# Five strips of the shared expert, from between the expert blocks to the end of the merge

### What does this kernel compute?

```python
x = x + ga * attention(layernorm(x) * (1 + ca) + sa)
h = layernorm(x) * (1 + cb) + sb
xf = h.reshape(-1, 128)                       # 8192 tokens
top_w, top_i = top_k(xf @ gate_w + gate_b, 2)
combine = (softmax(top_w)[:, :, None] * one_hot(top_i, 8)).sum(axis=1)
for e in range(8):
    out += combine[:, e:e+1] * (gelu(xf @ w1[e] + b1[e]) @ w2[e] + b2[e])
shared = gelu(xf @ ws1 + bs1) @ ws2 + bs2     # hidden size 512
x = x + gb * (out + shared)
```

### What was edited?

The strips 11 to 15 of the shared expert leave `AFTER` and stand at the end of the second half's list in `END`. `AFTER` is empty; the code that reads the tables is as it was. The five strips then run on TensorE, ScalarE and VectorE behind strips 7 to 10, ahead of the first expert block. Of the list, VectorE adds strip 7 between `number` and `place`, and all others behind `place`. No arithmetic is added or dropped, and GpSimd's program stays the same.

```diff
         MIDDLE = {5: 3, 6: 4, 7: 5, 8: 6}
-        END = {4: (0, 1, 2), 8: (7, 8, 9, 10)}
-        AFTER = {3: 11, 10: 12, 17: 13, 24: 14, 31: 15}
+        END = {4: (0, 1, 2), 8: (7, 8, 9, 10, 11, 12, 13, 14, 15)}
+        AFTER = {}
```

### What does the profiler show before the change?

How to read it: one execution, slowest core, us unless ns; L and a number is a source line. 1 busy time by engine, 2 the same in 40 slices (tenths; PEclk the granted TensorE clock), 3 DMA queues, 4 the chain that set the end, 5 groups by cost and what they waited for, 6 DMA issues and landing times.

```text
span 969.6 us, 16093 instructions
## 1 busy us (share of the span) xinstructions
PE 815.3 (84%) x5241; PEld 717.9 (74%) x5241; DVE 661.0 (68%) x1311; ACT 382.1 (39%) x786; POOL 630.7 (65%) x404
## 2 busy tenths in 40 slices
PE   4898999999999995356878787999999979999930
PEld 3787888888888885356466556899998979999830
DVE  4379898989999989254544354466555557777745
ACT  4323324141423100163645532465556436555510
POOL 1979597988879796100067742577777766888850
PEclk9999999999999998587899989999999989999975
DMA  4871010101010000452031121344444254756626
GB/s 166 259 226 25 19 44 1 44 1 43 0 43 22 1 22 1 155 192 97 13 108 50 53 61 34 106 148 133 132 132 151 92 175 149 223 165 214 194 97 198
DMA packets 73436, 96.70 MB, mean 100 GB/s; under 512 B 26432, under 2 KB 47696, under 8 KB 73232
## 3 DMA queue, kind: packets, MB, share of 16 engines
q1 hardware_dynamic: 64272, 77.00, 26.1%
q0 software_dynamic: 9088, 18.76, 5.6%
HBM read 58.20 MB, written 37.52 MB: 99 GB/s over the span
## 4 chain that ended last, share of the span: by engine, by line
PE 21%; POOL 18%; DVE 7%; issue 6%; ACT 3%; DMA 2%; SPq 0%; DVEq 0%; POOLq 0%; ACTq 0%
POOL results_scratch L794 11%; PE ps L878 5%; PE ps L910 4%; POOL slots_scratch L786 4%; PE ps L870 3%; PE ps L859 2%; DMA feed_space<-results_scratch 2%; PE ps L840 2%; PE ps L899 1%; POOL feed_space L809 1%; PE ps L901 1%; PE ps L900 1%; POOL feed_space L806 1%; POOL feed_space L804 1%; DVE feed_x L1072 1%
## 5 line engine op out<-in xcount | busy, mean ns | idle before, releaser
L218 POOL TENSOR_TENSOR attend_qk_prod<-attend_qkv 128x2048 f32<-128x2048 f32 x64 | 235.5, 3707 | 65.6 <-ACT attend_qkv L301 65.6
L552 PE MATMUL ps<-attend_qk_prod,ident 128*128 128x256 f32 x1024 | 229.1, 381 | 0.0
L786 POOL DMA_INDIRECT slots_scratch<-feed_h_rows,feed_slot x128 | 126.0, 984 | 150.2 <-DVE feed_slot L1173 111.8
L552 PEld LDWEIGHTS ps<-attend_qk_prod,ident 128*128 128x128 f32 x1024 | 195.1, 192 | 29.0
L794 POOL DMA_INDIRECT results_scratch<-feed_space,feed_row x156 | 156.0, 1000 | 75.6 <-issue 40.3
L1015 ACT ACTIVATE feed_space<-ps,b 128x256 f32<-128x256 f32 x312 | 123.0, 475 | 146.3 <-PE ps L901 146.1
L899 PE MATMUL ps<-feed_x_high,w_high 128*128 128x256 f32 x312 | 96.4, 309 | 15.3 <-DVE w_low L1189 8.1
L421 DVE TENSOR_REDUCE attend_sums<-attend_pv_prod_dve 128x128 f32<-128x2048 f32 x48 | 107.7, 2269 | 0.0
L414 DVE TENSOR_TENSOR attend_pv_prod_dve<-ps,attend_qkv 128x2048 f32<-128x2048 f32 x48 | 107.1, 2258 | 0.0
L910 PE MATMUL ps<-feed_w,feed_space 128*128 128x128 f32 x768 | 93.8, 276 | 0.0
L910 PEld LDWEIGHTS ps<-feed_w,feed_space 128*128 128x128 f32 x768 | 89.9, 193 | 0.0
(11 more groups left out here) (162 smaller groups left out, 1380.5 us busy)
## 6 DMA issues: line engine op xcount, KB each, us to landing
feed_w<-in_w_parts SPq DMA_DIRECT2D x48, 256.0 KB
slots_scratch<-attend_blank SPq DMA_DIRECT2D x13, 780.0 KB, 10.7
feed_ex<-slots_scratch SPq DMA_DIRECT2D x78, 130.0 KB, 2.9
feed_space<-results_scratch SPq DMA_DIRECT2D x32, 256.0 KB
mod_rows<-in_w_parts SPq DMA_DIRECT2D x30, 256.0 KB, 3.1
attend_x<-in_x SPq DMA_DIRECT2D x8, 512.0 KB, 4.4
o_scratch<-attend_out SPq DMA_DIRECT2D x8, 512.0 KB, 3.4
merged<-in_x SPq DMA_DIRECT2D x8, 512.0 KB, 3.6
```

Of the source, the lines that this page charges most:

```text
L218: nc.gpsimd.tensor_tensor(qk_prod[c % QK_RING][:, :, :, :], q.unsqueeze(3).to_broadcast([P, D, H, H]), kk.unsqueeze(2).to_broadcast([P, D, ...
L552: last = nc.tensor.matmul(score[g][:, j, :], ident[:, :], flat(qk_prod[c % QK_RING][:, d, :, :]), start=d == 0, stop=d == D - 1)
L786: nc.gpsimd.indirect_dma_start(scr["slots"], bass.IndirectOffsetOnAxis(ap=slot[h][:, k, t:t + 1], axis=0), h2_rows[h][:, t, :], None).then ...
```

### What were the times without the change?

| | |
|---|---|
| median of three runs | 974.16 us (964.4 to 976.8) |
| the profiled execution's own time | 971.48 us |
| its span in the trace | 969.6 us |
| TensorE busy | 815.3 us (84%) |
| VectorE busy | 661.0 us (68%) |
| GpSimd busy | 630.7 us (65%) |
| ScalarE busy | 382.1 us (39%) |
| mean granted TensorE clock | 0.936 |

### Did it help?

New time over old: 1.037, so slower.

The changed kernel takes 1008.45 us (median; 1003.64 to 1010.15) against 972.69 us before (four runs of each): a ratio of 1.037, 95% interval 1.029 to 1.045. That is 35.8 us slower. The span of its profiled execution is 1008.3 us.

The account below looks back on a forecast made before the run. The prediction took the second half's start to be bound by the first result's time plus GpSimd's own work. It summed 974 + 36.7 (five strips) - 2.9 (small waits) to about 1008 us, and predicted 1007 us, range 995 to 1016.

Parts of the forecast that it names:

- GpSimd's queue sets the start of the second half, and TensorE has nothing to give it: First half of the experts: the first result's time plus GpSimd's own work, about 157 us at least, sets the second half's start.
- A strip ahead of the first block costs 7.34 us, five cost 36.7 us: TensorE ahead of the first expert block: each strip takes 7.34 us, so five delay the first result by 36.7 us.
- Little of it is hidden by the routing: Strips ahead of the experts: all but the first are added behind the routing, slots out at 585 us; little overlap.
- GpSimd gains back at most 2.9 us: GpSimd in the first half: only its small waits for results after the first, 2.9 us in all, can be recovered.
- The second half keeps its length: Second half of the experts: it keeps its work and order, with no term in the sum.
- The way to the other side, TensorE setting the end 133 us after a later start: First half's end: TensorE sets it, 39 blocks in 133 us; time stays at 973 us; chance of within 2% 0.07.

### Why was the prediction right?

The main cause: the five strips of the shared expert, put ahead of the first expert block, hold that block's result back by 37.2 us. GpSimd has more than a hundred indirect DMAs to issue behind that result before the second half of the experts can start with block 39, and stands idle meanwhile (57.3 us in one piece, 20.1 before). It has no slack later to make it up: from the first result to the last scatter, which brings the second half's rows to their slots, its queue took 158.9 to 162.9 us in the four traces with six scatters ahead of that result, with TensorE full or waiting. With 38 more of the scatters let out during the delay, and the strips still moved, the kernel took 964.0 us instead of 1008.5.

- *GpSimd's queue sets the start of the second half, and TensorE has nothing to give it.* Right. With the five strips left out altogether, and nothing else changed, the kernel took 971.3 us against 973.3. The prediction began with two full engines and then let GpSimd alone set that start. The traces bear out the two: before the change TensorE was busy for 161.5 of the 163 us from the first result to the last scatter and waited only 4.2 us for block 39's load. The schedule was balanced, so taking work off TensorE alone did not help. In the changed kernel VectorE waited 39.8 us (6.5 before) for results to be sent, and TensorE 18.5 us (1.1 before) for VectorE.
- *A strip ahead of the first block costs 7.34 us, five cost 36.7 us.* Right within 1 us, partly by luck: the strips followed each other every 7.25 us, and the way from the first of the second half's scatters to the first expert matmul grew by 36.3 us. The first block then took another 0.9 us to its result (11.35 us, 10.43 before), a term that the prediction doesn't have. Moving only two strips cost 14.7 us (11 to 22).
- *Little of it is hidden by the routing.* Right: the slots were out at 590 us, with six of the list's nine strips still to start on TensorE, and these stand in full ahead of the experts.
- *GpSimd gains back at most 2.9 us.* Right for the change: from the first result to the last scatter it took 160.7 us instead of 162.9, and its waits for later results fell from 2.9 to 0.6 us. The 2.9 us are no firm bound: with the strips left out it took 158.9 us.
- *The second half keeps its length.* Right within 1 us (193.6 and 192.6 us from the start of the last scatter's issue to the end).
- *The way to the other side, TensorE setting the end 133 us after a later start.* It did not happen as the kernel stood, but it is what the kernel does once the queue is short: with 44 instead of six scatters ahead of the first result, TensorE's expert matmuls ran with hardly a wait (2.7 us behind the first one), and block 39's came 138.2 us behind it, at 781.1 us of the span instead of 822.4.

The forecast rise of 33 us and the measured 35.8 us lie closer than the runs can tell: the interval of the ratio goes from 28 to 44 us.

In the first half of the experts TensorE's lower clock is not the cause, as far as these runs show. Its mean granted clock between the first result and the last scatter fell from 1.00 (all of it at 2.4 GHz) to 0.92 (part of it at 1.2 GHz), in a stretch in which it stood waiting again and again. With the strips left out it fell too, to 0.95, and the time did not rise: TensorE waited for VectorE there as well.

The Trainium skill bears on how such a queue is read. The page "Perfetto Trace Analysis" says, in its section on the SWDGE DMA instruction, that the profile's end of such an instruction is the end of descriptor generation and not of the data's movement. The traces here agree: a scatter's row lasts 0.96 us, and its data lands 2.3 us (median) from its issue. What fills the queue here is therefore the rows of GpSimd with the 0.30 us between them; the landing comes on top only once, behind the last scatter (2.38 us from its issue).

### What carries over to other kernels?

Two engines were full at once here: taking work off one of them moved nothing, and work put ahead of the stretch that they share was paid in full, as long as the queue's order stayed. Before moving work to a seemingly quiet place, look for the in-order queue that is fed from behind it, and ask what that queue could send meanwhile: here the scatters were ready, and only their place behind the first result kept them back. Moving both together, work and queue order, turned a loss of 3.7% into a gain of about 1%. Whether the queue's order alone would have won as much, with the strips left where they were, was not tried.

### What did the runs show of the hardware that was not expected?

Indirect DMAs issued back to back by GpSimd follow each other every 1.26 us (0.96 us of issue and 0.30 us between) although a scatter takes 2.3 us (median) from its issue to its landing. The page "DMA: Bandwidth & Descriptors" of the Trainium skill, in its anatomy of a DMA on the GpSimd path, puts the fixed cost of one at about 2.0 us and most of that on the write's receipt; the 2.3 us here are near it. In this queue of 124 transfers it is the 1.26 us that counted. The pace was the same with TensorE full and with TensorE waiting.

The stretch ahead of the second half's first scatter, the same work in all kernels here, ended at 585.6 to 590.4 us in five traces. From 520 to 540 and from 540 to 560 us the mean granted clock was 0.91 and 1.00 in the two traces in which that scatter went out first (the kernel before and the one with two strips moved), and 0.83 to 0.84 in both stretches in the other three. The same work of the merge, between two instructions of VectorE that lie around there, took 29.2 us (515.87 to 545.06 us) in the kernel before and 33.1 us (516.57 to 549.62 us) in the changed one, so most of the 4.7 us by which that scatter came later goes together with the lower clock. The other three are the kernels with no strip between the expert blocks; whether that is more than chance, and so whether these microseconds belong to the change, five traces do not show.
